# Interleaving the high and low convolution taps by columns, and loading the experts' weights one expert at a time

**Profiler page.** How to read it: one execution, slowest core, us unless ns; L and a number is a source line. 1 busy time by engine, 2 the same in 40 slices (tenths; PEclk the granted TensorE clock), 3 DMA queues, 4 the chain that set the end, 5 groups by cost and what they waited for, 6 DMA issues and landing times. The chain is left out here.

```text
span 1683.1 us, 33594 instructions; the slowest of 8 cores (1659.2 to 1683.1 us)
## 1 busy us (share of the span) xinstructions
PE 1467.5 (87%) x12114; PEld 983.1 (58%) x12114; DVE 1246.7 (74%) x2647; ACT 1046.5 (62%) x1643; POOL 463.3 (28%) x612
## 2 busy tenths in 40 slices
PE   5857989799899899899986879977989886799998
PEld 2325667576666577667664535535666664466665
DVE  6865667577676577667646988978999995488888
ACT  3534555455555465555544648956888885688886
POOL 5000221212222122212226831102555554111110
PEclk9988999899999999999997989987999997599999
DMA  9998999999999999999960000000000000011212
GB/s 249 249 218 193 206 225 224 211 214 224 208 222 202 215 229 232 213 226 229 210 134 1 1 1 1 1 1 2 3 3 3 3 2 2 16 55 55 55 55 59
DMA packets 77958, 204.01 MB, mean 121 GB/s; under 512 B 17204, under 2 KB 36344, under 8 KB 77618
## 3 DMA queue, kind: packets, MB, share of 16 engines
q1 hardware_dynamic: 49756, 106.37, 26.6%
q10 hardware_dynamic: 28038, 95.50, 25.6%
HBM read 169.38 MB, written 4.89 MB: 104 GB/s over the span
## 5 line engine op out<-in xcount | busy, mean ns | idle before, releaser
L538 PE MATMUL p_large<-tile_x,p_matrices 128*128 128x240 f16 (+5 forms) x1440 | 430.6, 299 | 13.5 <-DVE p_matrices L684 13.5
L539 PE MATMUL p_large<-tile_x,p_matrices 128*128 128x240 f16 (+5 forms) x1440 | 430.4, 299 | 0.0
L540 PE MATMUL p_large<-tile_x,p_matrices 128*128 128x240 f16 (+5 forms) x1440 | 429.4, 298 | 0.0
L511 POOL TENSOR_TENSOR x<-x,p_small_part 128x336 f32<-128x336 f32 x47 | 43.1, 917 | 582.8 <-ACT p_small_part L648 582.8
L599 ACT ACTIVATE p_matrices<-taps 128x1920 f16<-128x1920 f16 x96 | 172.4, 1796 | 28.5 <-issue 28.5
L538 PEld LDWEIGHTS p_large<-tile_x,p_matrices 128*128 128x128 f16 x1440 | 147.0, 102 | 69.0 <-ACT p_matrices L599 14.2
L692 DVE BATCH_NORM_STATS2 p_part<-p_y 128x6 f32<-128x448 f32 x96 | 60.2, 627 | 170.6 <-PE p_means L578 89.1
L539 PEld LDWEIGHTS p_large<-tile_x,p_matrices 128*128 128x128 f16 x1440 | 142.3, 99 | 55.0 <-issue 3.9
L540 PEld LDWEIGHTS p_large<-tile_x,p_matrices 128*128 128x128 f16 x1440 | 142.4, 99 | 51.7 <-issue 5.0
L1790 POOL TENSOR_TENSOR a_p_lo<-a_p_f,a_p_hi 128x384 f16<-128x384 f32 x128 | 114.3, 914 | 120.3 <-ACT a_p_f L1641 119.6
L621 ACT ACTIVATE p_y<-p_large 128x336 f32<-128x336 f32 x96 | 42.4, 442 | 148.1 <-PE p_large L540 148.1
(11 more groups left out here) (354 smaller groups left out, 4019.0 us busy)
## 6 DMA issues: line engine op xcount, KB each, us to landing
taps<-lines ACTq DMA_DIRECT2D x186, 480.0 KB, 9.0
x_c<-in_x_tile SPq DMA_DIRECT2D x48, 448.0 KB, 9.0
p_ring_x<-tile_x SPq DMA_DIRECT2D x192, 83.5 KB
m_gates<-gates SPq DMA_DIRECT2D x16, 588.0 KB, 4.9
p_x_in<-in_x_tile SPq DMA_DIRECT2D x20, 448.0 KB, 8.3
x<-in_x_own SPq DMA_DIRECT2D x12, 672.0 KB, 10.4
p_ring_x<-tile_x SPq DMA_DIRECT2D x96, 75.5 KB
p_x_in<-in_x_tile SPq DMA_DIRECT2D x20, 336.0 KB, 9.8
```

What stands on the lines that cost most here:

```text
L538: pe.matmul(out, t_hi, hi, start=first, stop=False)
L539: pe.matmul(out, t_hi, lo, start=False, stop=False)
L540: return pe.matmul(out, t_lo, hi, start=False, stop=last)
```

**Starting point.**

- time, median of 3 runs: 1680.32 us (1675.71 to 1707.78)
- the profiled execution: 1684.87 us, span of its slowest core 1683.1 us
- spans of the 8 cores: 1659.2 to 1683.1 us
- PE busy: 1467.5 us (87%)
- DVE, ACT, POOL busy: 1246.7, 1046.5, 463.3 us
- DMA: 204.01 MB in 77958 packets; over 90% busy in 20 of 22 slices up to 840 us, little after

**Reference program.**

```python
def _dw_conv_bn(x, w, gamma, beta):
    k = w.shape[-1]; p = k // 2
    y = conv_general_dilated(x, w, (1, 1), ((p, p), (p, p)), feature_group_count=C)
    mean, var = y.mean((0, 2, 3)), y.var((0, 2, 3))
    return (y - mean) * rsqrt(var + EPS) * gamma + beta

x = x + _dw_conv_bn(_ln_c(x), w_large, ...) + _dw_conv_bn(_ln_c(x), w_small, ...)   # 31x31 and 5x5
t = t + ffn(_ln_t(t))            # binarised weights
x = x + window_attention(_ln_c(x))
t = t + mixture_of_experts(_ln_t(t))   # gate, w1, b1, w2, b2 of 4 experts
```

**Change tried.** High and low taps of a channel now lie in one line, column by column (40 high values, then 40 low ones), so the pitch of a column is 80 values, not 40. A channel still takes two transfers, but each one fills 64 partitions (8 tap columns x 8 rows) with 38 columns of both halves, 6,080 bytes a partition, where one filled 128 partitions with 48 columns of one half, 3,840 bytes. The columns that are no longer loaded are zeros, which GpSimd writes once into the three buffers ahead of the first load. The line goes to DRAM in one store in place of two. The experts' weights, loaded all at one channel before, are loaded for one expert at channels 17, 19, 21 and 23, the gate and the rest at 25; DVE prepares them from channel 36 on, not 32.

```diff
--- before.py
+++ after.py
@@ -34,10 +34,12 @@
 RBLOCKS, CBLOCKS = HW // TR, 4
 LAST_COLS = HW - (CBLOCKS - 1) * TC
 BROW = RBLOCKS * B
-STEP = TR + KL + 1
+TALL = TR + KL + 1
+STEP = 2 * TALL
 LARGE_AT = TC * STEP + TR
+TAP_COLS = 8
 RUN = 3 * TC * STEP
-LINE = RUN + (TC - 1) * STEP + TR
+LINE = (4 * TC) * STEP
 EDGE = KS // 2
 EDGE_ROWS, EDGE_COLS = TR + 2 * EDGE, TC + 2 * EDGE
 SMALL_COLS = EDGE_COLS + TC - 1
@@ -128,9 +130,12 @@
 def load_taps(eng, lines, channel_buffers, c):
 
     (x_c, taps, small_taps, x_loaded, t_loaded, small_loaded) = channel_buffers
-    for half in range(2):
-        eng.dma_start(taps[c % RING][:, half, :], bass.AP(lines.tensor, lines.offset + (half * C + c) * LINE,
-                                                          [[STEP, TC], [1, TR], [1, RUN]])).then_inc(t_loaded[c % RING], 16)
+    for k in range(TC // TAP_COLS):
+        first = TC - (k + 1) * TAP_COLS + 1
+        filled = slice(first * STEP, (first + KL + TAP_COLS - 1) * STEP)
+        at = lines.offset + c * LINE + (k * TAP_COLS + first) * STEP
+        eng.dma_start(taps[c % RING][k * TAP_COLS * TR:(k + 1) * TAP_COLS * TR, filled],
+                      bass.AP(lines.tensor, at, [[STEP, TAP_COLS], [1, TR], [1, filled.stop - filled.start]])).then_inc(t_loaded[c % RING], 16)
 
 
 def load_small_taps(sp, small_lines, channel_buffers, n):
@@ -175,8 +180,7 @@
         sem = nc.alloc_semaphore
         wl = sb("p1_wl", [C, KL, KL])
         ws = sb("p1_ws", [C // 2, 2, KS, KS])
-        line_hi = sb("p1_line_hi", [C, LINE], F16)
-        line_lo = sb("p1_line_lo", [C, LINE], F16)
+        line = sb("p1_line", [C, LINE], F16)
         small_line = sb("p1_small_line", [C // 2, EDGE_ROWS, SMALL_COLS, TR, 2, 2], F16)
         x_in = sb("p1_x_in", [PIX, XRING, CH, COLS])
         x_sq = sb("p1_x_sq", [PIX, SQRING, CH, COLS])
@@ -193,6 +197,7 @@
         squared, paired, summed, sq_summed, folded, mean_made, root_loaded, stat, dev_done = (
             sem(f"p1_{n}") for n in ("squared", "paired", "summed", "sq_summed", "folded", "mean_made", "root_loaded", "stat", "dev_done"))
         ffn, attention = (prepare(nc, ctx) for prepare in (prepare_ffn, prepare_attention))
+        taps_cleared, taps_of_ring = sem("p1_taps_cleared"), channel_buffers[1]
         block = ctx.enter_context(nc.Block())
 
         def taps_of(line, at, pitch, k):
@@ -214,7 +219,8 @@
                     cols = slice(0, (CBLOCKS - 1) * BROW)
                     sp.dma_start(x_in[some, n % XRING, :, cols], x_tile[n, some, :, cols]).then_inc(x_loaded[n % XRING], 16)
             load_pair(sp, x_tile, channel_buffers, 0)
-            sp.wait_ge(lines_stored, 48)
+            sp.wait_ge(lines_stored, 32)
+            sp.wait_ge(taps_cleared, RING)
             load_taps(sp, lines, channel_buffers, 0)
             load_small_taps(sp, small_lines, channel_buffers, 0)
             for n in range(1, PLACES):
@@ -232,12 +238,9 @@
                 act.wait_ge(x_loaded[n % XRING], 16 + 32 * (n // XRING))
                 before(act, sq_summed, n - SQRING + 1, CH // 2)
                 act.activation(x_sq[:, n % SQRING], x_in[:, n % XRING], ACT.Square).then_inc(squared, 1)
-                if n == LINES_STORED:
-                    act.wait_ge(hi_made, 1)
-                    act.dma_start(lines[0], line_hi[:]).then_inc(lines_stored, 16)
                 if n == LINES_STORED + 2:
                     act.wait_ge(lo_made, 1)
-                    act.dma_start(lines[1], line_lo[:]).then_inc(lines_stored, 16)
+                    act.dma_start(lines, line[:]).then_inc(lines_stored, 16)
                 if n == SMALL_STORED:
                     act.wait_ge(small_made, 4 * EDGE_ROWS)
                     act.dma_start(small_lines, small_line[:].rearrange("n a b r v h -> n (a b r v h)")).then_inc(lines_stored, 16)
@@ -250,7 +253,7 @@
             act.wait_ge(summed, CHUNKS)
             act.activation(mean_sq[:], total[:, 0:COLS], ACT.Square, scale=1.0 / C).then_inc(stat, 1)
             act.activation(pix_mean[:], total[:, 0:COLS], ACT.Copy, scale=1.0 / C).then_inc(mean_made, 1)
-            act.wait_ge(cleared, 3)
+            act.wait_ge(cleared, 2)
             act.activation(root[:], eps[:], ACT.Sqrt).then_inc(root_loaded, 1)
             act.wait_ge(root_loaded, 1)
             act.wait_ge(stat, 3)
@@ -264,6 +267,8 @@
             ffn.pool(pool)
             attention.pool(pool)
             pool.memset(tile_x[:], 0.0).then_inc(tiles_set, 1)
+            for t in taps_of_ring:
+                pool.memset(t[:], 0.0).then_inc(taps_cleared, 1)
 
         @block.tensor
         def _(pe):
@@ -285,19 +290,18 @@
         @block.vector
         def _(dve):
             dve.memset(total_sq[:], 0.0).then_inc(sums_cleared, 1)
-            for t in (line_hi, line_lo):
-                dve.memset(t[:], 0.0).then_inc(cleared, 1)
+            dve.memset(line[:], 0.0).then_inc(cleared, 1)
             dve.memset(eps[:], LNC_EPS).then_inc(cleared, 1)
             dve.wait_ge(sums_cleared, 1)
 
             def lines_high(dve):
-                dve.wait_ge(cleared, 3)
+                dve.wait_ge(cleared, 2)
                 dve.wait_ge(w_loaded, 32)
-                dve.tensor_scalar(taps_of(line_hi, LARGE_AT, STEP, KL), wl[:], W_SCALE, None, ALU.mult).then_inc(hi_made, 1)
+                dve.tensor_scalar(taps_of(line, LARGE_AT, STEP, KL), wl[:], W_SCALE, None, ALU.mult).then_inc(hi_made, 1)
 
             def lines_low(dve):
                 dve.wait_ge(hi_made, 1)
-                dve.scalar_tensor_tensor(taps_of(line_lo, LARGE_AT, STEP, KL), wl[:], W_SCALE, taps_of(line_hi, LARGE_AT, STEP, KL),
+                dve.scalar_tensor_tensor(taps_of(line, LARGE_AT + TALL, STEP, KL), wl[:], W_SCALE, taps_of(line, LARGE_AT, STEP, KL),
                                          ALU.mult, ALU.subtract).then_inc(lo_made, 1)
 
             def rows_of_small():
@@ -402,7 +406,7 @@
         block = ctx.enter_context(nc.Block())
         PREPARE, MOVE, SPREAD, CONVOLVE, MOMENTS, VARIANCE, FINISH = 0, 1, 3, 4, 5, 6, 7
 
-        EXPERTS_LOADED, EXPERTS_HALVED = 20, 32
+        EXPERTS_LOADED, EXPERTS_HALVED = (17, 19, 21, 23, 25), 36
         BIASES_PLACED = (4, 7, 10, 13)
 
         first_of_pair = lambda stage: lambda c: stage(c // 2) if c % 2 == 0 else None
@@ -427,7 +431,7 @@
 
         def every_shift(c, half):
 
-            whole = taps[c % RING][:, half, :]
+            whole = taps[c % RING][:, half * TALL:]
             return bass.AP(whole.tensor, whole.offset, [list(whole.ap[0]), [TR, 5], [STEP, 3 * TC], [1, TR]])
 
         def spread_to(c, half):
@@ -478,8 +482,8 @@
                 if c % X1_CHUNK == 0:
                     n = c // X1_CHUNK
                     sp.dma_start(x1[:, n * X1_CHUNK:(n + 1) * X1_CHUNK, :], x_own[n]).then_inc(x1_loaded[n % 2], 16)
-                if c == EXPERTS_LOADED:
-                    experts.load(sp)
+                if c in EXPERTS_LOADED:
+                    experts.load(sp, EXPERTS_LOADED.index(c))
                 if c in BIASES_PLACED:
                     place_biases(sp, bias_dram, rel_bias, placed, BIASES_PLACED.index(c))
 
@@ -1819,11 +1823,12 @@
     loaded, scaled, halved, step, drawn = (
         sem(f"m0_{n}") for n in ("loaded", "scaled", "halved", "step", "drawn"))
 
-    def load(sp):
-        for e in range(EXPERTS):
+    def load(sp, e):
+        if e < EXPERTS:
             sp.dma_start(first[0:C, e * HID:(e + 1) * HID], w1[e]).then_inc(loaded, 16)
             sp.dma_start(second[:, e], w2[e].rearrange("(m p) c -> p m c", p=128)).then_inc(loaded, 16)
             sp.dma_start(bias2[:, e:e + 1], b2[e].rearrange("(n o) -> n o", o=1)).then_inc(loaded, 16)
+            return
         sp.dma_start(first[C:BIASED, :], b1.rearrange("(o e) n -> o (e n)", o=1).broadcast_to([2, EXPERTS * HID])).then_inc(loaded, 16)
         sp.dma_start(gate[0:C, :], gate_w).then_inc(loaded, 16)
         sp.dma_start(gate[C:BIASED, :], gate_b.rearrange("(o n) -> o n", o=1).broadcast_to([2, EXPERTS])).then_inc(loaded, 16)
@@ -2263,7 +2268,7 @@
 def program(nc, x_tile, x_own, in_group, w_large, w_small, bn_scale, bn_shift, w1t, b1, w2t, b2, qkv_w, qkv_b, proj_w, proj_b,
             bias_table, rel_index, gate_w, gate_b, ew1, eb1, ew2, eb2, out):
     dram = lambda name, shape, dt=F32: nc.dram_tensor(name, shape, dt).ap()
-    lines = dram("lines", (2, C, LINE), F16)
+    lines = dram("lines", (C, LINE), F16)
     small_lines = dram("small_lines", (C // 2, SMALL_LINE), F16)
     bias_dram = dram("biases", (2 * HEADS, WTOK * WTOK), F16)
     gate_dram = dram("gates", (TILES * NCHUNK * EXPERTS, CHUNK))
@@ -2296,7 +2301,7 @@
         tile_x = right("tile_x", [PIX, RING, TILE_RUN], F16)
         tiles_set, biases_stored = nc.alloc_semaphore("tiles_set"), nc.alloc_semaphore("biases_stored")
         channel_buffers = (right("x_c", [PIX, PLACES, 2, COLS], F32),
-                           [right(f"taps{u}", [PIX, 2, RUN], F16) for u in range(RING)],
```

(1 more changed line is left out.)

**Forecast.** In the convolution, PE (busy 646.3 of 700 us) and DMA (97%, 219 GB/s) were taken as close limits. Of 49.8 plus 8.7 us of waits about 42 us would come back, giving 1638 us, range 1622 to 1668.

**After the run.** Change in run time: +7.3%.

The changed kernel took 1804.46 us (median of 4), beside 1681.56 us for the kernel before: a ratio of 1.0734, 95% interval 1.0673 to 1.0794. It is slower by 7%, and moves 20 MB less. Medians count every execution; ratios leave out the few in which the cores of one die ran at a lower granted clock and took longer (1836.29 us for the changed kernel, 1707.78 for the one before).

What follows compares the result with a forecast made beforehand.

Steps and rivals of the forecast that it cites:

- DMA congestion causes PE's waits: First matmul of the small kernel: 49.8 us of PE waits on SP-queue transfers, which share the DMA engines with the taps.
- 1.52 MB a channel at 219 GB/s leaves room, so about 42 us of waits come back: Convolution: a channel moves 1.52 MB, not 1.72, asking 209 GB/s of 219; about 42 us of waits return.
- Transfers to 64 partitions are no worse, since one of 448 KB landed in 8.3 us: Taps transfers: filling 64 partitions looks no worse, as 448 KB landed in 8.3 us, beside 9.0 us over 128 partitions.
- The strongest way to the other side: Taps' queue: 6 KB packets delay SP's small ones, or half the ports fill; waits grow a third, about 1697 us; slower 0.07.
- Spreading the experts' weights removes a burst: Convolution: spreading the loads of 1.2 MB of expert weights removes one burst of DMA traffic; no separate time given.
- Clearing on GpSimd: GpSimd: the new clearing falls into its 88.7 us of waiting.
- the copies: DVE: copies out of the taps still read 1920 elements, 1140 ns.

**Why the prediction was wrong.**

The prediction was 1638 us, 42 us faster; the change made the kernel 123 us slower.

**The main cause.** A taps transfer of the changed kernel reads 8 tap columns x 8 rows, so the slowest dimension of its source pattern is 8, where it was 16, and it runs on 8 of the 16 DMA engines. Three measurements show it. The taps' queue lost 13,504 packets, which is exactly what 64 rows and 8 completions a transfer give in place of 128 and 16, with the one store that fell away. With nothing changed but the source pattern, to 64 starts in one dimension (same bytes, packets and 64 partitions, but not the taps that belong there), the time fell from 1804.5 to 1709.7 us, and the packets rose by 8 a transfer. With the kernel before given a pattern of 8 x 16 starts (128 partitions, 3,840-byte packets, again other taps), the time rose from 1684.1 to 1888.9 us in one execution, 1679.0 to 1845.8 us for the median of cores 0 to 3, and the packets fell by 8 a transfer. The first of these two gives the size for the change: 95 of the 123 us.

**How it reaches the end.** From 150 to 850 us the DMA records of the changed kernel are:

```profile
q1 hardware_dynamic: 29861, 56.71, 36.8%
q10 hardware_dynamic: 10903, 58.90, 30.5%
```

Shares are of 16 engines. If the taps' 30.5% lies on 8 of them, those are busy 61.0 + 36.8 = 97.8% (taking the SP queue, q1, as spread evenly), as full as all 16 were before (97%), and the other 8 only 36.8%. The SP queue's transfers use the full engines too, and they landed later: those of the next channels' x, 448 KB each, after 12.1 us in place of 9.0. The small taps and the moved edges of x come by the same queue, and PE's wait for them, ahead of the small kernel, grew from 49.8 to 131 us in 700 us. That the transfers wait for their last part on a full engine is argued from these numbers, as the trace does not name the engines. PE's granted clock over the same 700 us was 0.90 of full speed in place of 0.97.

The page "DMA: Bandwidth & Descriptors" of the Trainium skill, in the section on why a DMA increments its semaphore by 16 and not by 1, states that the number of engines is the largest one up to 16 that divides the slowest dimension of both patterns, and that on hardware queues the lowest-numbered ones are used. By that rule it is 8 for 8 x 8 starts into 64 partitions, and 16 for 16 x 8 or 64 starts. The packet counts of this case agree: 8, 16 and 16. Which engines they were the trace does not show.

**The steps of the prediction, one by one.**

- *DMA congestion causes PE's waits.* It held. With 4% fewer taps bytes than before, on 16 engines and 128 partitions, the wait was 33.5 us in place of 49.8 and the kernel took 1659.0 us, 0.9866 of before (0.9834 to 0.9897); on 8 engines the wait was 131 us.
- *1.52 MB a channel at 219 GB/s leaves room, so about 42 us of waits come back.* This step failed. It took for granted the rate that all 16 engines had given; the rate of the changed kernel is 166 GB/s. A mean share and a total rate are capacities only as long as each transfer is spread as before.
- *Transfers to 64 partitions are no worse, since one of 448 KB landed in 8.3 us.* The comparison was with the wrong thing. That transfer, of the first stage, reads 64 plain rows, whose slowest dimension is 64. The taps' 64 rows are written as 8 x 8. The number of partitions was looked at, and the pattern was not.
- *The strongest way to the other side: large packets, or half the ports, about 1697 us.* The mechanisms were rivals worth naming, but not the main one, and the waits grew to more than twice, not by a third. What may be theirs is near that size: the changed kernel on 16 engines took 1709.7 us, 25 to 30 us above before, and with 3,040-byte packets in place of 6,080 it took 1686.1 us. At 128 partitions 7,360-byte packets took 1723.3 us, and 3,680-byte ones 1659.0.
- *Spreading the experts' weights removes a burst.* Alone it gave 1.0006 (0.9979 to 1.0034): nothing to measure. Clearing on GpSimd and the copies cost next to nothing: the first large matmul started at 119.4 us in place of 117.8, and a DVE copy out of the taps took 1140 ns before and after.

**What stays open.** With 64 partitions, 16 engines and 3,040-byte packets the kernel moves 0.205 MB less a channel than before and still takes 1.0014 of its time, with 194 GB/s at 93% busy. So the bytes saved did not become time, and a busy engine moved less: 194/0.93 = 209 GB/s at full share, in place of 219/0.97 = 226. The size of the packets does not explain that: on 16 engines (slowest core, 150 to 850 us) a taps packet to 128 partitions moved 14.8, 13.9 and 14.1 bytes a ns at 3,680, 3,840 and 7,360 bytes, and one to 64 partitions 13.2 and 12.7 at 3,040 and 6,080. Writing to 64 partitions at a time can be the reason. The page "SBUF — State Buffer" of the Trainium skill, in the section on the DMA port swizzle, states that partitions 0 to 63 reach half of the memory's ports. But both kernels with 64 partitions on 16 engines also read their rows 18 bytes apart, another pattern than the real taps, and no run here tells these two apart. Nor do the runs tell whether it is the packet or the whole transfer that must not be large.

**What to carry to other kernels.**

When a DMA is reshaped, look at the slowest dimension of its pattern first: cutting 16 x 8 rows into 2 of 8 x 8 halves the engines, and a saving of 21% in the bytes of the taps became a loss of 7% in time. A mean DMA share well under 100% beside growing waits for transfers was the sign of it here, and the packets of the queue, counted against rows and transfers, show it. Where another queue's small transfers are what the compute engine waits for, try the bulk in smaller transfers and packets: two transfers of 460 KB in 3,680-byte packets took 1659.0 us, one of 920 KB in 7,360-byte packets 1723.3. The first of these forms, with all 128 partitions and only the columns that are needed, was the only one here that gained: 1.3% (1.0 to 1.7%).

**What the runs showed that I had not expected.**

- A transfer leaves one 4-byte packet for each engine that it runs on, as far as these counts show: +1,488 and -1,488 packets for 186 transfers in the two kernels that changed only the pattern, and up to 16 and up to 8 taps packets under way at once. So the packets of a queue, counted, tell on how many engines its transfers run.
- With the taps on 8 engines a single 3,840-byte packet took 204 ns on the mean in place of 277 on 16. I had reckoned with 250 ns and 240 to 370 us of loss; it was about 167 us on the median of cores 0 to 3.
- Twice the packet and transfer size at the same bytes cost some 60 us with 128 partitions, and 24 us with 64.
